# A transformer block on one core: a first stage in half chunks, a reordered router, and moved loads and GpSimd work

## What was changed

- First stage: transposes go two tiles late into two alternating PSUM tiles of half a chunk each, and the parts are split off by half chunk. Weights are loaded and split in two halves; the first chunk's tokens come next, then the rope table. The scratch has a new layout, so that a chunk's high or low part is one store (before: eight). The stacks of group 0 are loaded after the fourth chunk's stores instead of after the sixth's. The scaling of the bias tables and their high part move from VectorE to ScalarE (the factor 8 is in the table); VectorE keeps the low part. Loops are unrolled.
- Projection: GpSimd adds all biases first, and makes a chunk's low query part only after VectorE's scaling of the chunk three later.
- Router: a chunk's rows are loaded once, into one of four buffers, for both the transposes and the scatter (before: twice, two buffers each). Its weights are loaded and split in halves, behind the first chunk. Logits, their transposes and counts of a chunk, and the next chunk's transposes, are put between the hidden blocks of the following or same chunk. Semaphores for chunk loads are shared over stages.

```diff
+        t_ps = [s.pb(f"t_ps{i}", (P, 4, 2 * P)) for i in range(2)]
...
+        def halves(u):
+            return u // 2 % 2, slice(u % 2 * 2 * P, (u % 2 + 1) * 2 * P), u % 2
...
+            for k in range(CK):
+                sp.dma_start(w[:, k, :], wt[:, k, :]).then_inc(w_in[k], 16)
+            sp.dma_start(x_all[:, :, 0:CH], xt[:, :, 0:CH]).then_inc(x_in[0], 16)
+            sp.dma_start(rope[:, :, :, :, :], io["rope"]).then_inc(rope_in, 16)
+            sp.dma_start(ident[:, :], io["ident"]).then_inc(rope_in, 16)
+            sp.dma_start(btab[0:TAB, :], io["bias_tab"]).then_inc(tab_in, 16)
+            sp.dma_start(slope[0:TAB, :], io["slope_rep"]).then_inc(tab_in, 16)
+            sp.dma_start(x_all[:, :, CH:S], xt[:, :, CH:S]).then_inc(x_in[1], 16)
...
-            def store(i):
-                for c in range(2):
-                    sp.wait_ge(thi_done, 2 * i + c + 1)
-                    sp.wait_ge(tlo_done, 2 * i + c + 2)
-                    for k in range(4):
-                        for part, tile in ((0, t_hi[c][:, k, :]), (1, t_lo[c][:, k, :])):
-                            for r in range(2):
-                                g = i * 4 + 2 * (k % 2) + r
-                                sp.dma_start(io["qk_scr"][g, part, k // 2, :, c * CH:(c + 1) * CH],
-                                             tile[64 * r:64 * r + 64].bitcast(F32)).then_inc(out_done[c], 16)
-            with sp.Fori(0, B - 1) as i:
-                store(i)
+            def store(n):
+                i, c = divmod(n, 2)
+                for u in ((2 * n, 2 * n + 1) if n == CHUNKS - 1 else (None,)):
+                    cols = slice(0, CH) if u is None else halves(u)[1]
+                    sp.wait_ge(thi_done, 2 * n + 2 if u is None else u + 1)
+                    sp.wait_ge(tlo_done, 2 * n + 2 if u is None else u + 1)
+                    for part, tile in ((0, t_hi[c]), (1, t_lo[c])):
+                        sp.dma_start(io["qk_scr"][i, part, :, :, c * CH + cols.start:c * CH + cols.stop].rearrange("k p t -> p k t"),
+                                     tile[:, :, cols].bitcast(F32)).then_inc(out_done[c], 16)
+            for n in range(CHUNKS):
+                store(n)
+                if n == 3:
+                    for c in range(2):
+                        sp.wait_ge(out_done[c], 32)
+                    sp.wait_ge(bout, 128)
+                    sp.wait_ge(rows_done, 1)
+                    sp.wait_ge(vones, 2)
+                    load_stacks(sp, io, Group.of(0), keep["q_stack"], keep["k_stack"], keep["stack_in"])
             for c in range(2):
-                sp.wait_ge(out_done[c], 512)
-            sp.wait_ge(bout, 128)
-            sp.wait_ge(rows_done, 1)
-            sp.wait_ge(vones, 2)
-            load_stacks(sp, io, Group.of(0), keep["q_stack"], keep["k_stack"], keep["stack_in"])
-            store(B - 1)
-            for c in range(2):
-                sp.wait_ge(out_done[c], 256 * B + 256)
+                sp.wait_ge(out_done[c], 32 * (B + c))
...
+            def split_t(u):
+                c, cols, buf = halves(u)
+                act.wait_ge(t_done, 2 * u + 2)
+                if u == 2:
+                    act.wait_ge(bout, 128)
+                if u >= 4:
+                    act.wait_ge(out_done[c], 32 * (u // 4))
+                nc.scalar.activation(t_hi[c][:, :, cols], t_ps[buf][:, :, :], ACT.Copy).then_inc(thi_done, 1)
+            def bias_table(half):
+                act.wait_ge(tab_in, 32)
+                nc.scalar.activation(bval[half][0:TAB, :], btab[0:TAB, :], ACT.Copy, scale=slope[0:TAB, half:half + 1]).then_inc(bstep, 1)
+                act.wait_ge(bstep, 2 * half + 1)
+                nc.scalar.activation(b_hi[half][0:TAB], bval[half][0:TAB, :], ACT.Copy).then_inc(bstep, 1)
+            split_x(0)
...
+            for m in range(TT):
+                act.wait_ge(qkv_done, m + 1)
+                i, n = m // 8, m // 4
+                v_out = keep["v"][:, 4 * i:4 * i + 4, m % 8, :].rearrange("p g (h e) -> p g h e", e=VW)
+                nc.scalar.activation(v_out[:, :, :, 0:D], v_ps[m % 2][:, 0:C].rearrange("p (g h d) -> p g h d", g=4, d=D),
+                                     ACT.Copy).then_inc(v_done, 1)
+                if m % 4 == 0 and n + 1 < CHUNKS:
+                    split_x(n + 1)
+                if m in (0, 1):
+                    bias_table(m)
+                if m % 2 == 1 and m >= 3:
+                    split_t((m - 3) // 2)
...
+            def transposes(m):
+                u = m // 2
+                if m == 0:
+                    pe.wait_ge(rope_in, 32)
+                pe.wait_ge(y_done, m + 1)
+                if m % 2 == 0 and u >= 2:
+                    pe.wait_ge(tlo_done, u - 1)
+                for k in range(4):
+                    ins = nc.tensor.transpose(t_ps[u % 2][:, k, m % 2 * P:(m % 2 + 1) * P], y[m % 2][:, k * P:(k + 1) * P], ident[:, :])
+                ins.then_inc(t_done, 1)
+            for m in range(TT):
+                n, c = m // 4, m // 4 % 2
                 if m % 4 == 0:
+                    pe.wait_ge(xlo_done, n + 1)
+                if m >= 2:
+                    pe.wait_ge(rope_done, m - 1)
+                    pe.wait_ge(v_done, m - 1)
+                tok = slice((m % 4) * P, (m % 4 + 1) * P)
+                for out, cols in ((qk_ps[m % 2][:, :], slice(0, 2 * C)), (v_ps[m % 2][:, 0:C], slice(2 * C, 3 * C))):
+                    prods = [(a[:, kc, tok], b[:, kc, cols]) for kc in range(CK)
+                             for a, b in parts3(x_hi[c], x_lo[c], w_hi, w_lo)]
+                    for j, (a, b) in enumerate(prods):
+                        ins = nc.tensor.matmul(out, a, b, start=(j == 0), stop=(j == len(prods) - 1))
+                ins.then_inc(qkv_done, 1)
+                if m >= 2:
+                    transposes(m - 2)
+            for m in (TT - 2, TT - 1):
+                transposes(m)
...
-            for step in range(CHUNKS + 3):
-                new, old = skewed(step, 0), skewed(step, 3)
-                if new is not None:
-                    bias_x(new)
-                if old is not None:
-                    split_q(old)
+            for n in range(CHUNKS):
+                bias_x(n)
+            for n in range(CHUNKS):
+                pool.wait_ge(x1_done, min(n + 3, CHUNKS))
+                split_q(n)
...
-        x2 = [s.sb(f"x2{c}", [P, TPC, C], F32) for c in range(2)]
-        x_send = [s.sb(f"x_send{c}", [P, TPC, CW], F32) for c in range(2)]
+        x_send = [s.sb(f"x_send{c}", [P, TPC, CW], F32) for c in range(4)]
...
+            def load(n):
+                sp.dma_start(x_send[n % 4][:, :, 0:C], chunk_rows(io["x2_scr"][0:T], n)).then_inc(in_done[n % 4], 16)
+            sp.dma_start(ident[:, :], io["ident"]).then_inc(ident_in, 16)
+            load(0)
+            for k in range(CK):
+                sp.dma_start(w_raw[:, k, :], io["rw1"][k * P:(k + 1) * P, :]).then_inc(w_in[k], 16)
...
+            for n in range(4, CHUNKS):
+                sp.wait_ge(t_done, n - 3)
+                sp.wait_ge(sent[n % 4], 128)
+                load(n)
...
+            for n in range(CHUNKS):
                 for m in range(HM):
+                    relu(n, m)
+                    if m == 0 and n:
+                        copy_l(n - 1)
+                    if m == 3 and n + 1 < CHUNKS:
+                        split_x(n + 1)
...
-            def body(i, first, last):
-                for c in range(2):
-                    n = 2 * i + c
-                    hidden(n, c)
-                    if not (first and c == 0):
+            transpose_x(0)
+            pe.wait_ge(w_split, CK + 1)
+            for n in range(CHUNKS):
+                for m in range(HM):
+                    hidden(n, m)
+                    if m == 0 and n:
+                        logits(n - 1)
+                    if m == 1 and n:
+                        transpose_l(n - 1)
+                    if m == 3 and n + 1 < CHUNKS:
+                        transpose_x(n + 1)
+                    if m == 4 and n:
                         count(n - 1)
-                    logits(n, c)
-                    if not (last and c == 1):
-                        transpose_x(n + 1, 1 - c)
-                    transpose_l(n)
-            transpose_x(0, 0)
-            body(0, True, False)
-            with pe.Fori(1, B - 1) as i:
-                body(i, False, False)
-            body(B - 1, False, True)
-            count(2 * B - 1)
+            logits(CHUNKS - 1)
+            transpose_l(CHUNKS - 1)
+            count(CHUNKS - 1)
```

More of the change, by code:

```diff
@@ L73, in parts3, with stack_rows @@
     return ((hi_a, hi_b), (hi_a, lo_b), (lo_a, hi_b))
+def stack_rows(io, g, part, qk):
+    rows = slice(g % 2 * HG * D, (g % 2 + 1) * HG * D)
+    return io["qk_scr"][g // HG, part, 2 * qk + g % HG // 2, rows, :].rearrange("(j s d) t -> s d j t", s=2, d=D)
 def load_stacks(sp, io, g, qs, ks, stack_in):
@@ L124, in stage_qkv @@
         btab = s.sb("btab", [P, S], F32)
```

(161 more changed lines are left out.)

240 lines of the change are left out of this document (75 added, 165 removed).

## The program it belongs to

```python
x = _layernorm(x + _L0_attn_ref(x, L0_attn_qkv_w, ...), axis=-1)
x = _layernorm(x + _L0_xattn_ref(x, ctx_1024, ctx_1024, mask, ...), axis=-1)
x = _layernorm(x + _L0_ffn_ref(x, rw1, rb1, rw2, rb2, ew1, eb1, ew2, eb2), axis=-1)

# _L0_attn_ref
qkv = (x @ qkv_w.T).reshape(B, N, 3, H, D).transpose(2, 0, 3, 1, 4)
q = q * cos + _rotate_half(q) * sin
k = k * cos + _rotate_half(k) * sin
attn = jnp.einsum('bhqd,bhkd->bhqk', q, k) * SCALE + alibi[None]
out = jnp.einsum('bhqk,bhkd->bhqd', jax.nn.softmax(attn, axis=-1), v)
return out.transpose(0, 2, 1, 3).reshape(B, N, C) @ proj_w.T + proj_b

# _L0_ffn_ref, the part that routes
logits = jax.nn.relu(x @ rw1 + rb1) @ rw2 + rb2
vals, ids = jax.lax.top_k(logits, K)
m = jax.nn.one_hot(ids.reshape(N * K), E, dtype=jnp.int32)
pos = jnp.cumsum(m, axis=0) - 1
pos_tok = jnp.take_along_axis(pos, ids_f[:, None], axis=1)[:, 0]
keep = (pos_tok < CAP).astype(x.dtype)
```

## Baseline

| | |
|---|---|
| median of 3 runs | 2038.29 us (2037.46 to 2040.51) |
| profiled execution, its span | 2030.64 us, 2028.8 us |
| mean granted TensorE clock | 0.923 |
| TensorE matmul, VectorE, ScalarE, GpSimd busy | 83%, 68%, 49%, 23% |
| first matmul of qkv; last transpose starts | 13.02 us; 136.57 us |
| first matmul of attention | 160.37 us |
| first transpose, first hidden matmul of the router | 1396.54 us, 1400.96 us |
| last scatter of the router starts | 1570.08 us |

### Profiler output for the unedited kernel

How to read it: one execution, slowest core, us unless ns; L and a number is a source line. 1 busy time by engine, 2 the same in 40 slices (tenths; PEclk the granted TensorE clock), 3 DMA queues, 4 the chain that set the end, 5 groups by cost and what they waited for, 6 DMA issues and landing times. The chain is left out here.

```text
span 2028.8 us, 38213 instructions
## 1 busy us (share of the span) xinstructions
PE 1688.6 (83%) x15124; PEld 1151.3 (57%) x15124; DVE 1381.8 (68%) x2334; ACT 990.5 (49%) x1612; POOL 474.6 (23%) x312
## 2 busy tenths in 40 slices
PE   5755999999999999998574888875885699999980
PEld 5642444444444444443463776854663599888980
DVE  5557788888888888881585878751233567777736
ACT  2221777777777777777242545542332333333310
POOL 4423000000000000000141633320345244454430
PEclk9975999999999999999797999977997799999995
DMA  6688444545555544400644112104221333444225
GB/s 198 145 171 242 70 63 63 70 69 69 72 69 69 72 65 66 63 11 7 204 166 158 60 53 76 52 11 141 84 75 58 96 82 93 113 107 95 35 27 171
DMA packets 133219, 183.06 MB, mean 90 GB/s; under 512 B 31985, under 2 KB 98945, under 8 KB 132037
## 3 DMA queue, kind: packets, MB, share of 16 engines
q1 hardware_dynamic: 119620, 158.77, 35.0%
q0 software_dynamic: 13440, 22.07, 5.1%
HBM read 114.69 MB, written 69.47 MB: 91 GB/s over the span
## 5 line engine op out<-in xcount | busy, mean ns | idle before, releaser
L649 DVE TENSOR_REDUCE att_row_max<-att_ring 128x2 f32<-128x1024 f32 x512 | 602.5, 1221 | 120.0 <-PE att_ring L723 60.3
L633 ACT ACTIVATE att_w_exp<-att_s_ps 128x512 f32<-128x512 f32 x1024 | 548.3, 596 | 232.2 <-PE att_s_ps L758 157.0
L785 PE MATMUL att_a_ps<-att_w_exp,att_v_group 128*32 128x512 f32 x2048 | 273.0, 605 | 0.2 <-ACT att_w_exp L633 0.2
L744 PE MATMUL att_s_ps<-att_q_stack,att_k_stack 62*128 62x512 f32 x640 | 182.0, 480 | 0.0
L571 POOL COPY att_eyes<-keep_slope_eye 128x384 bf16<-128x384 bf16 x16 | 8.1, 506 | 655.7 <-PE att_s_ps L758 632.4
L744 PEld LDWEIGHTS att_s_ps<-att_q_stack,att_k_stack 62*128 62x128 f32 x640 | 84.4, 184 | 124.0 <-ACT att_w_exp L633 112.9
L2069 POOL DMA_INDIRECT x_scr<-ex_y,ex_home x64 | 106.0, 1656 | 180.8 <-DVE ex_y L2158 166.1
L2113 ACT ACTIVATE ex_hid<-ex_h_ps,ex_b 128x512 f32<-128x512 f32 x128 | 87.2, 686 | 114.9 <-DVE ex_h_lo L2168 63.1
L2168 DVE TENSOR_TENSOR ex_h_lo<-ex_hid,ex_h_hi 128x512 fp32r<-128x512 f32 x128 | 138.5, 1082 | 4.4
L715 PE MATMUL att_ring<-att_k_stack,att_q_stack 60*128 60x512 f32 x640 | 131.5, 451 | 6.3 <-DVE att_att L676 3.2
L758 PE MATMUL att_s_ps<-att_eyes,keep_past_bf 64*128 64x64 bf16 x3840 | 133.9, 193 | 0.0
(11 more groups left out here) (270 smaller groups left out, 3813.8 us busy)
## 6 DMA issues: line engine op xcount, KB each, us to landing
first_w_raw<-ew SPq DMA_DIRECT2D x16, 1024.0 KB, 7.5
att_k_stack<-qk_scr SPq DMA_DIRECT2D x120, 128.0 KB
keep_k_stack<-qk_scr SPq DMA_DIRECT2D x72, 128.0 KB
rows_scr<-att_zeros POOLq DMA_DIRECT2D x8, 1040.0 KB, 22.1
ex_rows<-rows_scr SPq DMA_DIRECT2D x16, 520.0 KB, 4.7
qk_scr<-qkv_t_hi SPq DMA_DIRECT2D x64, 128.0 KB, 2.3
qk_scr<-qkv_t_lo SPq DMA_DIRECT2D x64, 128.0 KB, 2.3
cr_q<-q_scr SPq DMA_DIRECT2D x16, 512.0 KB, 5.2
```

What stands on the lines that cost most here:

```text
L633: nc.scalar.activation(w_exp[(STEPS * g.n + st) % SETS][h][:, :], s_ps[v % BANKS][:, :], ACT.Exp).then_inc(exp_done, 1)
L649: nc.vector.tensor_reduce(out, ring[place.slot][:, :, :], AX.X, ALU.max).then_inc(ring_free, 1)
L744: ins = nc.tensor.matmul(s_ps[v % BANKS][:, :], ks[g.buf][rows, c, j, kt * P:(kt + 1) * P], qs[g.buf][rows, j, c * CH:(c + 1) * CH], start ...
L785: ins = nc.tensor.matmul(a_ps[32 * h:32 * h + 32, :], vg[g.buf][:, kt, h * VW:h * VW + 32], w_exp[(STEPS * g.n + st) % SETS][h][:, :], sta ...
```

## Measured

The edit saved 3.6% of the run time.

The changed kernel takes 1965.16 us (median of four runs, 1962.87 to 1968.0) against 2037.88 us before: ratio 0.9641, 95% interval 0.9625 to 0.9658.

The account below looks back on a forecast made before the run. The prediction took no engine to bound the first stage and VectorE to pace the projection; 45 + 8 + 27 = 80 us, less 6 us kept back for DMA, gave 1964 us, range 1945 to 1990.

Parts of the forecast that it names:

- First stage, 45 us forecast: First stage up to attention: sooner matmuls, transposes without waits at a better clock, and a shorter end, 45 us in all.
- The earlier start: First stage: weights loaded by halves and tokens ahead of the tables start the matmuls some 4 us sooner.
- 31 were forecast: First stage: two half-chunk tiles and transposes two tiles late remove nearly all of 27.8 us standing, clock included: about 31 us.
- way to a slower kernel: First stage: stack loads queued ahead of later stores keep split buffers full, TensorE stops, clock halves: 2050 us; slower 0.03.
- 6 us kept back: Whole kernel: 6 us held off the gain, as DMA, busy 0.67 of the first stage, must move the same bytes faster.
- The term for the clock: First stage: a TensorE that doesn't stop holds more of its clock, granted 0.91 before; counted within the about 31 us.
- The stage's end: First stage behind the projections: one store per part and mid-stage loads leave VectorE's slope tables last, about 10 us gained.
- Projection, 8 us forecast: Projection: scaling takes 662 ns beside GpSimd, 410 where it rests; 32 times 252 ns is 8 us, VectorE pacing the stage.
- Router, 27 us forecast: Router: 7 us at the start, 15 us of idle time and 5 us at the tail, 27 us in all.
- The start: Router: TensorE first waits 20.6 us for split weights; half-sized loads ahead of the tables give back 7 us.
- The hidden blocks: Router, 1405 to 1545 us: TensorE idle 18.4 us for splits and logits; the new order covers 15 us with hidden matmuls.
- The tail: Router, 1545 to 1582 us, GpSimd's sixteen scatters: counting the chunk before the last half a chunk sooner gains 5 us.

## Review

### Why the forecast came true, and where its steps missed

The kernel was forecast at 1964 us (1945 to 1990) and took 1965.16 us against 2037.88 us before. The main cause is that TensorE stands less in two stages. In the first stage attention begins at 118.3 us instead of 160.4, 42.1 us sooner; around and in the router 28.9 us are gone, 18.4 of them idle time between the hidden blocks. Three parts of the change were taken out one at a time. With transposes one tile late instead of two the kernel took 1978.75 us, with sixteen 128 KB stores a chunk instead of two of 1 MB 1977.05 us, with the router's old order 1984.72 us: 13.6, 11.9 and 19.6 us more. The first two need not add up, as both may hide the same waits, and no run took out both. The half-chunk transpose tiles, the halved weight loads and the bias tables' move were not taken out, so their shares are argued.

- First stage, 45 us forecast, 42.1 measured, and the terms are off in both directions. The earlier start gave 4.2 us (4 forecast), and 2.4 to 3.8 in six other profiles with the same code up to there. Between first matmul and last transpose 124.5 us became 100.4: 24.1 us, where 31 were forecast, nearly all of the 27.8 us in which TensorE stood before the transposes and some 3 us of clock. The step that failed is that a TensorE freed of the wait for low parts would not stop any more. Only 13.9 us of idle time went. TensorE worked without rest at full clock from 20 to 40 and 60 to 80 us, but stood 11.9 us at 87 to 99 us: ScalarE waited for a split buffer whose store had been issued behind the 26 stack loads. The forecast had this only as its way to a slower kernel (2050 us), with 6 us kept back. With the loads in two batches, after the fourth and the fifth chunk, TensorE's projections waited 1.0 us, it ended at 96.9 us, and the kernel took 1956.06 us. The term for the clock was off the other way: TensorE's busy time fell by 10.2 us (96.6 to 86.4), where some 3 were meant. The mean granted clock rose from 0.91 to 0.95, which makes some 4 us of it (an estimate, 96.6 us times 1 - 0.91 / 0.95); the rest is not attributed.
- The stage's end, 10 us forecast, 13.8 measured (22.9 to 9.1 us). VectorE's slope tables are indeed last: they end at 117.5 us, and attention begins at 118.3. It depends on where the loads stand, though: with all of them after the sixth chunk TensorE ended at 96.6 us but attention began at 124.8, and the kernel took 1968.52 us. DMA was busy for 0.96 of 80 to 120 us. The DMA engines' time is a second limit, now that TensorE needs 10 us for a chunk. Bytes alone don't tell it: with the stack loads the engines were busy for 1.03 of 60 to 80 us at 200 GB/s, and for 0.56 of 20 to 40 us at 194 GB/s.
- The Trainium skill ("DMA: Bandwidth & Descriptors", Queues, rings and completion order) says that a DMA engine takes the descriptors of one queue in the order of its ring. The trace agrees: the low part's store issued at 76.0 us behind the loads landed at 95.7 and released ScalarE, 19.6 us where 6.5 is the median. The Trainium skill's same page (Issuing engines are not separate DMA queues) says that another issuing engine would use the same 16 DMA engines; no run here tried that.
- Projection, 8 us forecast, 1.5 measured (106.9 to 105.4 us; 103.8 to 105.7 in the five variants that leave the stage alone): a miss. The size of the slowdown was right, 8.1 us, in four of eight chunks with 2.0 us each, and all four are gone. What the forecast left out is that eight biases in a row stand beside the first chunk's norm: its scaling began 20.5 us after the stage's first transpose instead of 17.5 and took 3.40 us instead of 1.38, which is 5 us. From the last scaling to the end of the stage 1.7 us more passed, which nothing here explains and which vary between the profiles. With the biases spread behind the scalings the stage took 99.3 us. The Trainium skill ("GPSIMD Engine Reference", Specifications) states that GpSimd shares its SBUF interfaces with VectorE, against instructions in a two-port mode or with two SBUF inputs. The trace agrees for the second kind: a 128x4 product of two SBUF tiles took 2.26 us instead of 0.16. The scaling, which has one SBUF tile as input, was slowed too; that it ran in a two-port mode no trace here shows.
- Router, 27 us forecast, 28.9 measured: 4.8 + 21.3 + 3.3 - 0.5. The start gave 4.8 us (7 forecast), counted from SyncE's first load to the first hidden matmul: 15.6 us before, 10.8 after; the first transposes now wait for rows. The hidden blocks gave 21.3 us (15 forecast), 144.1 to 122.8: the old order put back made them 141.6 again, so the order has 18.8 of them. TensorE's idle time between them went from 18.4 us to nothing, so the forecast held back 3.4 us of idle time that the order did cover. It called all of it waiting for splits and logits; 3.3 us were waiting for rows from DMA, and those stayed away with the old order too. The other 2.9 us are busy time (125.6 to 122.8 us), 1.8 of them in the hidden products: the mean of two of the three products fell from 408 to 400 and 399 ns, that of the third rose from 418 to 421. The tail gave 3.3 us (5 forecast). From the last scatter to the experts 0.5 us were lost.
- Attention (821.6 to 821.8 us) didn't change, as forecast; the experts took 1.9 us more (405.9 to 407.8), and 407.0 to 408.3 in all variants, which nothing here explains.

The terms were 80 us and measured 72.5 (42.1 + 1.5 + 28.9) in the traces; the stages that weren't to change took 4.8 us more (0.2, 2.3 in cross-attention up to the router's first load, 1.9 and 0.4). That the total came out within 2 us is in good part luck: it rests on the 6 us kept back, on terms that missed in both directions, and on the 5 us by which the medians differ more than the traces.

### What to carry to other kernels

When an engine's idle time in a stage goes, look at what else moves per chunk in the shorter time: here DMA's busy share went from 0.57 to 1.03 between 60 and 80 us, and then it matters in what batches loads are put ahead of stores that return a buffer. Put transfers that nobody needs yet between the stores in pieces (1956.06 us here), not all at once (1965.16), and not near the stage's end (1968.52). Work moved away from a slow pair of engines has to be followed to its new neighbours, here from four of the chunks' norms to the first one.

### What the runs showed of the hardware that wasn't expected

- A DMA issue isn't always cheap for SyncE. A 512 KB store took it 0.36 us where nothing was queued, and 7.11 and 5.61 us when 26 stack loads and two 1 MB stores had been issued just before; everything after it waits for SyncE. The two 1 MB stores directly behind the loads still took 0.39 and 0.49 us.
- A VectorE instruction on 128x4 elements took 2.26 us beside one GpSimd add of 128x1024, against 0.16 us alone. It began 0.1 us after the add and ended with it (the add took 2.34 us), so it was held for the add's length and not slowed in proportion to its own size.
- After a stop of 11.9 us TensorE's first 512-column matmuls took 0.63 us and followed each other 0.43 us apart (the very first took 0.80), and 0.39 us, 0.23 apart, some 4 us later.
